# A graph network on eight cores: the first adjacency and the bias columns in one transfer, adjacencies ahead of the first weight, more warm-up matmuls, and new orders on every engine

## The diff under test

The first adjacency pair, the node mask and the two bias columns become one tensor and one transfer (`first`), and what waited for the columns waits for this transfer. Two adjacencies (first and adj:1) are issued ahead of w1, w3 is issued ahead of x:3, and qk, b3 and wv come last. The first o1, s2 and s3 products wait for the weight's high half at their start, and for its low half only where a pass reads it. The warm-up has 16 products instead of 6. All four engine orders are new; among other things add_b3:0 moves behind the low half of w3, the mask, two aT_lo and an o2_lo on GpSimd, and aT_hi:0 comes right behind shift1:0 on DVE.

```diff
@@ -35,30 +35,30 @@
 
 STORE_ORDER = (0, 1, 2)
 SP_ORDER = """
-x:0 x:1 weight:w1 adj:0 columns:0 adj:1 weight:w2 x:2 qk:0 adj:2 x:3 b3:0 weight:wv adj:3 qk:1 weight:w3
+x:0 x:1 first:0 adj:1 weight:w1 weight:w2 x:2 adj:2 weight:w3 x:3 adj:3 qk:0 qk:1 b3:0 weight:wv
 """
 PE_ORDER = """
-warm:6 zT:0/0 zT:1/1 o1:0/2 o1:1/3 m:0/4 s2:0/5 zT:2/6 o2:0/7 s2:1/0 o1:2/1 o2:1/2 zT:3/3 s3:0/5 s2:2/6 o1:3/0 x1:0/7
-m:1 o2:2/1 s3:1/3 s2:3/2 x1:1/5 s3:2/0 h2T:0/6 o2:3/7 x1:2/1 t:0/3 s3:3/4 h2T:1/5 agg:0/2 x1:3/0 agg:1/6 v:0/7 v:1/1
-h2T:2/4 t:1/2 t:2/0 agg:2/5 h2T:3/6 turn_w:0/4 agg:3/3 t:3/2 turn_p:0/4 v:2/6 v:3/5 turn_w:1/3 v:4/0 v:5/4 turn_p:1/7
-v:6/2 v:7/1
+warm:16 zT:0/0 zT:1/1 o1:0/2 o1:1/3 s2:0/4 s2:1/5 zT:2/6 o2:0/7 o1:2/0 o2:1/1 zT:3/2 s3:0/3 s2:2/4 m:0/5 o2:2/6 x1:0/7
+o1:3/0 s3:1/1 m:1 s2:3/3 x1:1/4 s3:2/2 h2T:0/6 o2:3/7 x1:2/0 t:0/1 s3:3/5 h2T:1/3 agg:0/4 x1:3/2 agg:1/7 v:0/6 v:1/0
+h2T:2/5 t:1/4 t:2/2 h2T:3/3 agg:2/7 turn_w:0/1 agg:3/5 t:3/4 turn_p:0/7 v:2/1 v:3/3 turn_w:1/5 v:4/2 v:5/7 turn_p:1/6
+v:6/4 v:7/0
 """
 ACT_ORDER = """
-h:0 h:1 zT_hi:0 zT_hi:1 o1:0 o1:1 h:2 s2:0 zT_hi:2 s2:1 o2:0 h:3 o1:2 zT_hi:3 s3_hi:0 o2:1 o1:3 s2:2 m_hi:0 o2:2
-s3_hi:1 h2:0 s2:3 s3_hi:2 h2T_hi:0 o2:3 h2:1 h2m_hi:0 h2m_hi:1 s3_hi:3 agg:0 h2T_hi:1 h2:2 h2m_hi:2 agg:1 h2T_hi:2
-h2:3 h2m_hi:3 h2T_hi:3 exp:0 agg:2 agg:3 p_col:0 scale_v:0 exp:1 p_col:1
+h:0 h:1 zT_hi:0 zT_hi:1 o1:0 o1:1 h:2 s2:0 s2:1 zT_hi:2 o2:0 h:3 o1:2 o2:1 s3_hi:0 zT_hi:3 s2:2 o2:2 o1:3 s3_hi:1 h2:0
+m_hi:0 h2m_hi:0 s2:3 s3_hi:2 h2T_hi:0 o2:3 h2:1 h2m_hi:1 s3_hi:3 agg:0 h2T_hi:1 h2:2 agg:1 h2T_hi:2 h2m_hi:2 h2:3
+h2m_hi:3 h2T_hi:3 agg:2 exp:0 agg:3 p_col:0 scale_v:0 exp:1 p_col:1
 """
 DVE_ORDER = """
-stats1:0 aggr1:0 stats1:1 aggr1:1 shift1:0 w_hi:w1 shift1:1 zT_lo:0 w_hi:w2 zT_lo:1 stats1:2 aT_hi:0 aggr1:2 o1_hi:0
-o1_lo:0 shift1:2 o1_hi:1 o1_lo:1 stats1:3 aggr1:3 w_hi:w3 aT_hi:1 zT_lo:2 aT_hi:2 shift1:3 w_hi:wv o2_hi:0 o1_hi:2
-zT_lo:3 o1_lo:2 o2_hi:1 s3_lo:0 x1:0 stats2:0 o1_hi:3 aggr2:0 o1_lo:3 o2_hi:2 s3_lo:1 m_lo:0 shift2:0 aT_hi:3 x1:1
-stats2:1 aggr2:1 s3_lo:2 h2T_lo:0 shift2:1 o2_hi:3 x1:2 stats2:2 aggr2:2 h2m_lo:0 shift2:2 s3_lo:3 h2m_lo:1 x1:3
-h2T_lo:1 stats2:3 aggr2:3 h2m_lo:2 shift2:3 h2T_lo:2 weigh:0 weigh:1 h2m_lo:3 least:0 h2T_lo:3 inverse:0 weigh:2
+stats1:0 aggr1:0 stats1:1 aggr1:1 shift1:0 aT_hi:0 shift1:1 w_hi:w1 zT_lo:0 w_hi:w2 zT_lo:1 stats1:2 aggr1:2 o1_hi:0
+o1_lo:0 shift1:2 aT_hi:1 o1_hi:1 o1_lo:1 aT_hi:2 stats1:3 aggr1:3 shift1:3 w_hi:w3 zT_lo:2 o2_hi:0 o1_hi:2 o1_lo:2
+s3_lo:0 w_hi:wv zT_lo:3 o2_hi:1 x1:0 stats2:0 aggr2:0 shift2:0 o1_hi:3 o2_hi:2 o1_lo:3 s3_lo:1 m_lo:0 x1:1 stats2:1
+aT_hi:3 s3_lo:2 aggr2:1 h2T_lo:0 o2_hi:3 shift2:1 x1:2 stats2:2 aggr2:2 h2m_lo:0 s3_lo:3 h2m_lo:1 x1:3 shift2:2
+stats2:3 h2T_lo:1 aggr2:3 weigh:0 shift2:3 h2T_lo:2 h2m_lo:2 weigh:1 h2m_lo:3 least:0 h2T_lo:3 inverse:0 weigh:2
 weigh:3 least:1 inverse:1 out:1 out:2 out:3
 """
 POOL_ORDER = """
-pow1:0 pow1:1 w_lo:w1 w_lo:w2 pow1:2 add_b3:0 add_b3:1 pow1:3 w_lo:w3 o2_lo:0 add_b3:2 aT_lo:0 aT_lo:1 o2_lo:1 w_lo:wv
-pow2:0 minus_mask:0 aT_lo:2 o2_lo:2 add_b3:3 aT_lo:3 pow2:1 o2_lo:3 pow2:2 pow2:3 add_v:0
+pow1:0 pow1:1 w_lo:w1 w_lo:w2 pow1:2 pow1:3 w_lo:w3 minus_mask:0 aT_lo:0 o2_lo:0 aT_lo:1 add_b3:0 w_lo:wv add_b3:1
+o2_lo:1 pow2:0 o2_lo:2 aT_lo:2 add_b3:2 add_b3:3 pow2:1 o2_lo:3 aT_lo:3 pow2:2 pow2:3 add_v:0
 """
...
@@ -104,7 +104,8 @@
         ident = sb("ident", [P, P])
         minus_half = sb("minus_half", [P, GB])
         zeros = sb("zeros", [P, 512], BF16)
-        columns = sb("columns", [P, B + 2 * C])
+        first = sb("first", [P, GB * P + B + 2 * C])
+        columns = first[:, GB * P:]
         mask_col = columns[:, 0:B]
         b1_col = columns[:, B:B + C]
         b2_col = columns[:, B + C:B + 2 * C]
@@ -117,7 +118,7 @@
 
 
         x_pair = per_pair("x_pair", [P, GB, F])
-        aT = per_pair("aT", [P, GB, P])
+        aT = [first[:, 0:GB * P].rearrange("p (g n) -> p g n", g=GB)] + [sb(f"aT{p}", [P, GB, P]) for p in range(1, PAIRS)]
         aT_hi = per_pair("aT_hi", [P, GB, P], F32R)
         aT_lo = per_pair("aT_lo", [P, GB, P], F32R)
         stats = per_pair("stats", [P, GB, 6])
@@ -170,7 +171,6 @@
         adj_loaded = sems("adj_loaded", range(PAIRS))
         qk_loaded = sems("qk_loaded", range(C))
         weight_loaded = sems("weight_loaded", WEIGHTS)
-        columns_loaded = sem("columns_loaded")
         b3_loaded = sem("b3_loaded")
 
         ident_zeroed = sem("ident_zeroed")
@@ -211,8 +211,11 @@
             def load_x(p):
                 sp.dma_start(x_pair[p][:], x[p]).then_inc(x_loaded[p], 16)
 
+            def load_first(_):
+                sp.dma_start(first[:], first_in).then_inc(adj_loaded[0], 16)
+
             def load_adj(p):
-                sp.dma_start(aT[p][:], adjT[p]).then_inc(adj_loaded[p], 16)
+                sp.dma_start(aT[p][:], adjT[p - 1]).then_inc(adj_loaded[p], 16)
 
             def load_qk(d):
                 sp.dma_start(qk[:, d], qkT[d]).then_inc(qk_loaded[d], 16)
@@ -220,13 +223,10 @@
             def load_weight(name):
                 sp.dma_start(raw[name][:], weights[name]).then_inc(weight_loaded[name], 16)
 
-            def load_columns(_):
-                sp.dma_start(columns[:], cols).then_inc(columns_loaded, 16)
-
             def load_b3(_):
                 sp.dma_start(b3_all[:], b3.partition_broadcast(P)).then_inc(b3_loaded, 16)
 
-            load = {"x": load_x, "adj": load_adj, "qk": load_qk, "weight": load_weight, "columns": load_columns, "b3": load_b3}
+            load = {"x": load_x, "first": load_first, "adj": load_adj, "qk": load_qk, "weight": load_weight, "b3": load_b3}
             for what, at in steps_of(SP_ORDER):
                 load[what](at)
 
@@ -257,7 +257,7 @@
 
             def negate_mask(_):
 
-                pool.wait_ge(columns_loaded, 16)
+                pool.wait_ge(adj_loaded[0], 16)
                 pool.tensor_scalar(minus_mask[:], mask_col, -SCALE, None, ALU.mult).then_inc(minus_mask_made, 1)
 
             def weight_low(name):
@@ -314,7 +314,7 @@
 
             def o1_whole(p):
                 if p == 0:
-                    act.wait_ge(columns_loaded, 16)
+                    act.wait_ge(adj_loaded[0], 16)
                 act.wait_ge(o1_done, p + 1)
                 for c in range(C):
                     last = nc.scalar.activation(feat[p][:, c], by_chunk("o1", p)[:, c], ACT.Relu, bias=b1_col[:, c:c + 1])
@@ -555,14 +555,20 @@
 
             def product_o1(p):
                 if p == 0:
-                    pe.wait_ge(weight_lo_made["w1"], 1)
+                    pe.wait_ge(weight_hi_made["w1"], 1)
                 pe.wait_ge(zT_hi_made, p + 1)
                 take_bank("o1", p)
                 terms = [(by_chunk("o1", p)[:, k], chunk(hi["w1"][:, c], k), chunk(lo["w1"][:, c], k), feat_hi[p][:, c], feat_lo[p][:, c])
                          for k in range(C) for c in range(C)]
-                passes(terms, ("high", "left"), first=True)
-                pe.wait_ge(zT_lo_made, p + 1)
-                passes(terms, ("right",), final=True).then_inc(o1_done, 1)
+                passes(terms, ("high",), first=True)
+                if p == 0:
+                    pe.wait_ge(weight_lo_made["w1"], 1)
+                    pe.wait_ge(zT_lo_made, p + 1)
+                    passes(terms, ("left", "right"), final=True).then_inc(o1_done, 1)
+                else:
+                    passes(terms, ("left",))
+                    pe.wait_ge(zT_lo_made, p + 1)
+                    passes(terms, ("right",), final=True).then_inc(o1_done, 1)
 
             def by_weight(product, p, g, weight):
 
@@ -575,11 +581,14 @@
 
             def product_s2(p):
                 if p == 0:
-                    pe.wait_ge(weight_lo_made["w2"], 1)
+                    pe.wait_ge(weight_hi_made["w2"], 1)
                 pe.wait_ge(o1_hi_made, p + 1)
                 take_bank("s2", p)
                 terms = by_weight("s2", p, 0, "w2") + by_weight("s2", p, 1, "w2")
-                passes(terms, ("high", "right"), first=True)
+                passes(terms, ("high",), first=True)
+                if p == 0:
+                    pe.wait_ge(weight_lo_made["w2"], 1)
+                passes(terms, ("right",))
                 pe.wait_ge(o1_lo_made, p + 1)
                 passes(terms, ("left",), final=True).then_inc(s2_done, 1)
 
@@ -593,11 +602,14 @@
 
             def product_s3(p):
                 if p == 0:
-                    pe.wait_ge(weight_lo_made["w3"], 1)
+                    pe.wait_ge(weight_hi_made["w3"], 1)
                 pe.wait_ge(o2_hi_made, p + 1)
                 take_bank("s3", p)
                 terms = by_weight("s3", p, 0, "w3") + by_weight("s3", p, 1, "w3")
-                passes(terms, ("high", "right"), first=True)
+                passes(terms, ("high",), first=True)
+                if p == 0:
+                    pe.wait_ge(weight_lo_made["w3"], 1)
+                passes(terms, ("right",))
                 pe.wait_ge(o2_lo_made, p + 1)
```

(10 more changed lines are left out.)

## The computation

```python
def reference(x, adj, nodemask, W1, b1, W2, b2, W3, b3, Wqk, Wv):      # x (64, 128, 256), adj (64, 128, 128), weights 256x256
    h = relu(layernorm(x))
    o1 = relu(einsum('bnm,bmh->bnh', adj, h @ W1) + b1)
    o2 = relu(einsum('bnm,bmh->bnh', adj, o1 @ W2) + b2)
    x = x + einsum('bnm,bmh->bnh', adj, o2 @ W3) + b3
    h = relu(layernorm(x))
    q, k = split(h @ Wqk, 2, axis=-1)                                   # Wqk is 256x512
    agg = einsum('bij,bjd->bid', adj, k * nodemask[:, :, None])
    w = (1 / sqrt(256)) * nodemask * einsum('bid,bid->bi', q, agg)
    return x + softmax(w, axis=1)[:, :, None] * (h @ Wv)
```

## The kernel as it stood

| what | value |
|---|---|
| time, median of 3 runs (lowest, highest) | 63.63 us (63.46, 64.03) |
| the profiled execution: time, span of its slowest core (core 3) | 63.4 us, 61.6 us |
| spans of the eight cores | 58.8 to 61.6 us |
| busy: PE, PEld, DVE, ACT, POOL | 53.5, 49.5, 42.5, 32.9, 27.6 us |
| PE busy from 7.4 to 13.8, 13.8 to 18.6, 18.6 to 24.0 us | 6.36 of 6.4, 4.16 of 4.8, 5.36 of 5.4 us |
| DVE busy from 48 to 54 us | 5.55 of 6.0 us |
| low half of w1 on POOL, at 7.52 us | 1.27 us |
| high half of w1 on DVE, at 7.02 us | 0.43 us |
| first o1_lo on DVE, at 16.13 us; second, at 18.23 us | 1.66 us; 0.69 us |
| second o1_hi on DVE, at 17.78 us | 0.41 us |
| DMA while loading, 7.4 to 13.8 us | 283 GB/s |

### Profiler output for the unedited kernel

One profiled execution on the slowest core, in us unless ns is written; L12 is line 12 of the kernel. 1 busy time (PEld: TensorE's weight loads), 2 busy tenths in 40 slices (PEclk: granted clock), 3 DMA queues, 4 the chain that ended last, 5 costly groups with the idle time before them and its releaser, 6 DMA issues.

```text
span 61.6 us, 1110 instructions; the slowest of 8 cores (58.8 to 61.6 us)
## 1 busy us (share of the span) xinstructions
PE 53.5 (87%) x388; PEld 49.5 (80%) x388; DVE 42.5 (69%) x122; ACT 32.9 (53%) x70; POOL 27.6 (45%) x33
## 2 busy tenths in 40 slices
PE   2950199999879999999999999999999999999920
PEld 0300199999659999999989997999999999999910
DVE  1059303594999972377497799898999897945950
ACT  5300863306437269752756259898699767462100
POOL 4004570619910944997947999376003100025000
PEclk9999999999999999999999999999999999999999
DMA  0796999982000000000000000000000000000484
GB/s 0 225 269 145 252 245 287 295 305 106 4 0 0 11 0 0 0 0 0 5 0 0 0 0 0 0 16 0 0 0 0 0 0 0 11 0 0 188 342 151
DMA packets 3029, 4.40 MB, mean 71 GB/s; under 512 B 464, under 2 KB 1360, under 8 KB 3024
## 3 DMA queue, kind: packets, MB, share of 16 engines
q1 hardware_dynamic: 3024, 4.33, 23.6%
HBM read 3.28 MB, written 1.05 MB: 70 GB/s over the span
## 4 chain that ended last, share of the span: by engine, by line
PE 77%; DMA 9%; DVE 6%; SPq 2%; ACT 1%; issue 1%; ACTq 0%
PE psum L522 55%; PE psum L553 9%; DMA aT<-in_adjT 9%; PE psum L591 6%; PE psum L619 3%; DVE feat_lo L428 3%; DVE feat_hi L424 2%; PE psum L542 1%; ACT feat L320 1%; SPq L212 1%; PE psum L663 1%; DVE x_pair L486 1%; SPq L221 1%; PE psum L657 0%; ACTq L318 0%
## 5 line engine op out<-in xcount | busy, mean ns | idle before, releaser
L304 ACT ACTIVATE h<-x_pair,shift,rstd 128x256 f32<-128x256 f32 x16 | 8.8, 598 | 8.6 <-DVE shift L411 8.6
L270 POOL TENSOR_TENSOR rstd<-ve,minus_half 128x2 f32<-128x2 f32 x8 | 6.4, 802 | 14.0 <-DVE ve L406 13.9
L553 PEld LDWEIGHTS psum<-aT,h 128*128 128x128 f32 x32 | 5.4, 261 | 4.7 <-DMA aT<-in_adjT 4.4
L553 PE MATMUL psum<-aT,h 128*128 128x128 f32 x32 | 6.0, 355 | 3.6 <-DMA aT<-in_adjT 3.5
L522 PE MATMUL psum<-w_hi,feat_hi 128*128 128x256 f32 x32 | 8.3, 292 | 0.2 <-DVE feat_hi L424 0.2
L522 PE MATMUL psum<-w_lo,feat_hi 128*128 128x256 f32 x32 | 8.0, 282 | 0.0
L396 DVE BATCH_NORM_STATS2 stats<-x_pair 128x6 f32<-128x256 f32 x16 | 6.0, 416 | 2.7 <-DMA x_pair<-in_x 2.6
L286 POOL TENSOR_TENSOR feat_lo<-feat,feat_hi 128x512 fp32r<-128x512 f32 x4 | 5.2, 1290 | 3.5 <-DVE feat_hi L432 3.5
L522 PEld LDWEIGHTS psum<-w_hi,feat_hi 128*128 128x128 f32 x32 | 6.1, 191 | 0.6 <-issue 0.6
L522 PEld LDWEIGHTS psum<-w_lo,feat_hi 128*128 128x128 f32 x32 | 6.1, 191 | 0.0
L277 POOL TENSOR_TENSOR x_pair<-x_pair,b_all 128x512 f32<-128x512 f32 x4 | 5.7, 1425 | 0.0
(11 more groups left out here) (75 smaller groups left out, 147.4 us busy)
## 6 DMA issues: line engine op xcount, KB each, us to landing
x_pair<-in_x SPq DMA_DIRECT2D x4, 256.0 KB, 4.7
w_raw<-in_w SPq DMA_DIRECT2D x3, 256.0 KB, 5.6
out<-x_pair SPq DMA_DIRECT2D x3, 256.0 KB, 2.0
aT<-in_adjT SPq DMA_DIRECT2D x4, 128.0 KB, 6.1
qk<-in_qkT SPq DMA_DIRECT2D x2, 256.0 KB, 7.2
wv_raw<-in_wv SPq DMA_DIRECT2D x1, 256.0 KB, 7.7
out<-x_pair SPq DMA_DIRECT2D x2, 128.0 KB, 1.9
b_all<-in_b SPq DMA_DIRECT2D x1, 128.0 KB, 7.8
```

The source lines that it names most:

```text
L270: pool.tensor_tensor(rstd[p][:], ve[p][:], minus_half[:], ALU.pow).then_inc(rstd_made[layer], 1)
L304: nc.scalar.activation(dst[p][:, g], x_pair[p][:, g], ACT.Relu, bias=shift[p][:, g:g + 1], scale=rstd[p][:, g:g + 1]).then_inc(made, 1)
L553: last = nc.tensor.matmul(by_chunk("zT", p)[:, c, g], chunk(h[p][:, g], c), aT[p][:, g], start=True, stop=True)
```

## A guess before measuring

The prediction took the kernel to be bound by TensorE (PE), 87% busy, with late, slow first products. Its terms, -3.1 - 0.3 - 1.0 + 0.5 = -3.9 us, less 0.1 us lost later, gave 63.63 - 3.8 = 59.8 us, range 58.3 to 61.6.

## Measured

Change in run time: -5.4%.

The changed kernel took 59.92 us (median of 4 runs, 59.55 to 60.35); the kernel before, run beside it, 63.55 us. The ratio is 0.946, with a 95% interval of 0.935 to 0.958, so the change gained 3.6 us. The profiled execution took 59.65 us, and its cores span 57.2 to 57.8 us, where those of before span 58.8 to 61.6 us: the slowest core gained 3.8 us, core 2, the fastest of before, 1.1 us.

The account below looks back on a forecast made before the run.

Parts of the forecast that it names:

- the largest term: First sixteen adjacency and twelve weight products run at a slow pace; sixteen warm-ups let them begin fast: 2.0 + 1.1 = 3.1 us gained.
- Start 0.3 us earlier: First adjacency product: its adjacency lands about 1 us earlier without w1 ahead, but h then sets the start; some 0.3 us gained.
- The price of the low half of w1: First weight product: w1 lands about 1 us later, its low half needs 0.42 + 1.28 us more; some 0.5 us lost.
- add_b3 on GpSimd, 1.0 us: Moving add_b3 ends contention stretching DVE's first o1_hi and o1_lo; half of these 2 us is covered, so 1.0 us gained.
- The 0.1 us set aside for a nearly full DVE: Towards the end, DVE is 5.5 of 6 us busy, so perhaps 0.1 us of the gain is lost later.

## Looking back

### Why the prediction named the largest term rightly and missed others

The prediction was 59.8 us, and 59.9 us was measured. Direction, size and the largest term were right. The sum also held a term of 1.0 us that by itself proved to be nothing, and lacked one of about 1 us that is real. That these two cancelled is luck.

**The main cause: the first products run at full pace.** With 16 warm-ups and nothing else changed the kernel before took 61.0 us, which is 2.5 of the 3.6 us; the changed kernel with 6 warm-ups took 61.2 us, 1.3 us more than with 16. The granted clock in the profile reads 1.00 all the while PE works in both kernels, the 2.4 GHz level, but the distance of the products shows two paces. Before, the first sixteen adjacency products came 0.21 us apart on the slowest core, later ones 0.11 us. Warm-up products of 512 columns came 0.43 us apart at first and 0.22 us after some microseconds; at one column per clock, an estimate, these are 1.2 and 2.4 GHz. That the slow pace is the clock is seen on two cores of the changed kernel with 6 warm-ups. Their granted clock reads 0.50 from 8 to 10 us, with the adjacency products 0.21 us apart, and 1.00 from 12 us on. After unbroken work the distance halved; with 6 warm-ups, followed by 3 to 4 us of idling for h or a transfer, the real products ran through the slow stretch. The Trainium skill, "TensorE: Matmul & The Clock Gate", section "What's actually happening", says that an idle array is gated to half its pulses and that sustained work lifts this; the distances and the 0.50 agree.

**Its size was read from the worst core.** The prediction counted 3.1 us, 2.0 for the adjacency products and 1.1 for the first weight products, from core 3, the slowest. The eight cores of that execution differed: from the first adjacency product to the first weight product it was 3.3 to 3.8 us, but the twelve weight products behind them 1.5 us on four cores, at most 2.0 us on three, and 2.7 us on core 3. The warm-ups alone measured 2.5 us, and in the changed kernel the ten additional ones were worth 1.3 us. So the mechanism was right and the term at least 0.6 us too large. The metric is the slowest core, and for that reason core 3 was nevertheless a better guide than a mean: in the repeated runs the mean span of the eight cores fell by 2.9 us (60.5 to 57.6), the largest by 3.6 us (61.7 to 58.1). With 16 warm-ups every core left the slow pace before its first real product, and this took away much of the difference between the cores.

The profiled executions show where the time went on the slowest core of each kernel. Each stretch begins where the one above it ends; in us:

| stretch of PE | before | 16 warm-ups alone | changed, 6 warm-ups | changed |
|---|---|---|---|---|
| until the first adjacency product starts | 7.45 | 6.97 | 6.99 | 7.56 |
| until the first weight product starts (16 adjacency products) | 3.44 | 3.11 | 3.41 | 1.83 |
| until the thirteenth weight product starts | 2.70 | 1.51 | 2.50 | 1.75 |
| until the last product ends | 45.4 | 44.6 | 43.8 | 43.8 |

The two columns of the changed kernel give what the slow pace cost there: 1.6 + 0.75 = 2.3 us, of which the longer warm-ups take back 0.6 us by a later start. The 2.5 us of the warm-ups alone hold something else as well: in the last row their slowest core is 0.8 us shorter. It lacks two waits for the halves of o1 that core 3 had before (shown below), and has one of 0.4 us for h.

**Start 0.3 us earlier: the warm-ups took most of it back.** The first product began at 6.9 to 7.6 us before, on average at 7.2, and at 6.6 to 7.6 us after, on average at 7.1; with 6 warm-ups in the changed kernel the average is 6.9. The adjacency does land sooner, but h and the warm-ups then set the start, and the slowest core even starts 0.1 us later than the slowest before. With w1 loaded ahead of the first adjacency again, the changed kernel took 60.04 us against 59.92: the place of w1 among the loads is worth 0.1 us, within the uncertainty. The one transfer for adjacency and columns and the new places of the later loads were not run by themselves. The price of the low half of w1 (0.5 us in the prediction) showed on four cores, 0.2 to 0.6 us, and on the slowest as no more than the 0.2 us by which its third row in the table exceeds 1.51.

**add_b3 on GpSimd, 1.0 us: this step failed.** The prediction took half of the 2 us by which a cast and a subtraction on DVE were stretched beside add_b3 (the first o1_hi and o1_lo of core 3). PE's waits for these two on that core sum to 0.6 us:

```profile
PE psum L522 <- DVE feat_lo L428: 0.4, 1, 0.4
PE psum L522 <- DVE feat_hi L424: 0.2, 1, 0.2
```

On the seven other cores that cast took 0.42 to 0.43 us. On six of them add_b3 stretched the shift of the third pair instead, and PE waited 0.3 to 0.4 us for h; one core had no wait. With the warm-ups alone, and add_b3 where it was, only three cores had such a wait, of 0.4 us. So what add_b3 costs hangs on what lies beside it. The first o1_hi of 1.38 us did fall to 0.43 us in the changed kernel, but the move by itself was no gain at the end. With 16 warm-ups and the changed kernel's whole GpSimd order the kernel before took 60.96 us, against 61.01 us with the warm-ups alone. add_b3 still has to run, and in that kernel it held up DVE at 23 us instead of 13 to 15, where every core's PE waited 0.36 to 0.77 us for a low half of o1 (feat_lo) of up to 1.8 us. In the changed kernel, with its other orders, add_b3 runs at 22 us too and PE has no such wait, so its new place may be worth something there; that was not run. By itself it was worth nothing. With 16 warm-ups, an order with three add_b3 ahead of the first adjacency's low half was even a loss of 1.3 us (62.31 us). The prediction priced the removal of contention at its old place and nothing at its new one.

**What it lacked: the other orders and loads, about 1 us.** From the kernel before with 16 warm-ups (61.0 us) to the changed one (59.9 us) there remain 1.1 us. The place of w1 and the GpSimd order measured no more than 0.1 us each by themselves, with uncertainties of 0.3 to 0.4 us. So most of it comes from the rest, alone or together with those two: the new PE, DVE and ScalarE orders, the later waits for low halves, the merged transfer and the other loads. The trace shows two of its ways. In the kernel with the warm-ups alone the second shift of the first layer lay behind w1's high half and beside GpSimd's low half, and took 1.21 to 1.27 us on three cores instead of 0.15; PE then waited 0.8 to 1.0 us for h. In the changed kernel that shift goes first, and no core waits for h between the first two pairs. And PE has the second s2 product ahead of the third pair: on the slowest core h of that pair is done at 14.6 us, and its products start only at 15.96 us. Behind the thirteenth weight product PE needed 44.0 to 45.4 us before, 44.0 to 44.6 us with the warm-ups alone, 44.5 to 44.9 us with the changed GpSimd order added, and 43.8 us on every core of the changed kernel, with 16 warm-ups and with 6. From the table, the slowest core gains 0.4 us ahead of that product and 0.8 us behind it. Which order gives which part was not run. The two causes overlap: the warm-ups are worth 2.5 us on the old orders and 1.3 us on the new ones, and the orders and loads 2.3 us with 6 warm-ups and 1.1 us with 16.

**Nothing was lost late.** The 0.1 us set aside for a nearly full DVE was not needed: PE has no wait of more than 0.1 us behind 13 us on any core.

### What to carry to other kernels

When the first real products of an otherwise dense PE are twice as far apart as the same products later, fill the wait ahead of them with products of zeros up to the point where their inputs arrive; here ten more gave 2.5 us in the old kernel and 1.3 us in the new one, although they start the real work no sooner. Look whether they end in time: in the changed kernel they held back the slowest core by about 1 us. A granted clock of 1.00 in the profile does not rule out the slow pace; compare the distance of equal products early and late. Read such a loss on all cores, since the slowest sets the time and can lose more than the others (2.7 us for twelve products here, 1.5 us on half of the cores). Do not count an instruction stretched by contention as a gain of moving its partner until you have looked at what the partner will run beside in its new place and whether something then waits for it.

### What was not expected of the hardware

The pace of PE doubled at different times on cores that did the same work: in the kernel before with 16 warm-ups these started at 1.18 us on every core and took 4.9 us on the quickest and 6.5 us on the slowest. The Trainium skill, "TensorE: Matmul & The Clock Gate", section "What's actually happening", says that the number of slow products varies from run to run; here it varied between cores of one run as well.

A GpSimd instruction with SBUF operands held a DVE one here until it ended, and did not slow it in proportion. With 16 warm-ups alone, the shift on two elements per partition took 1.25 us instead of 0.15 beside an add_b3, and it ended at 14.48 us where that add_b3 ended at 14.46. In the changed kernel a subtraction with one operand in PSUM (feat_lo) kept its 0.68 us beside GpSimd's subtraction for w2's low half. The Trainium skill, "SBUF — State Buffer", section "SBUF: two separate sides", describes the pair of ports that the two share as an exclusive lock for the whole instruction; these lines agree.
